# New order of the instructions of an attention and expert-layer kernel: 10 constant matmuls instead of 18, another sequence of loads, another sequence of work on every engine

### What is the reference?

```python
# _layernorm, _nan_clean, softmax as usual; x (4,512,512), ctx (4,64,512), mask (4,64)
h = _layernorm(x)
q = h @ Wq.T + bq;  k = clean(ctx) @ Wk.T + bk;  v = clean(ctx) @ Wv.T + bv
scores = clip(q @ k.T / sqrt(32), -50, 50)           # per head; masked ones -50
probs = softmax(scores) / (sum + 1e-8)
delta = clip(residual_scale, 0, 0.3) * ((probs @ v) @ Wo.T + bo)
x = x + _layernorm(delta) * ln_gamma + ln_beta
h = _layernorm(x)
logits = h @ router_w.T                              # 8 experts
gate = softmax(logits) * (one of the 2 largest)
out = x + sum_e gate[e] * (silu(h @ down_w[e].T) @ up_w[e].T)
```

### What does the change do?

Four kinds of edits, with nothing computed differently: 10 constant matmuls instead of 18 at the start of TensorE's list; a new `BANKS` table; new orders of the calls on all five engines; and a wait on the cleaned context that moves from ahead of the load of x of batch 1 to ahead of the expert weights. `weigh` has one more wait, for the clipped scores that it reads, since in the new order it may stand ahead of `sums`. The first and most telling stretches:

```diff
-WARM = 18
+WARM = 10
 # SyncE
-            def clean_wait():
+            def bv_load():
                 sp.wait_ge(ctx_ok, KC)
-
-            def bv_load():
                 sp.dma_start(bv_bc[:, :], rows(bv, P)).then_inc(bv_in, 16)

             def experts_load():
+                sp.wait_ge(ctx_ok, KC)
...
             small_load()
-            clean_wait()
             x1_load()
+            gamma_load()
+            wo_load()
+            bo_load()
+            experts_load()
             bv_load()
-            experts_load()
-            wo_load()
             load(2)
-            gamma_load()
-            bo_load()
-            hs_send(2)
             spread_out(0, 0)
             spread_in(0, 0)
+            spread_out(0, 1)
+            spread_in(0, 1)
+            hs_send(2)
             hs_fetch(2)
             load(3)
-            spread_out(0, 1)
-            spread_in(0, 1)
 # TensorE
             def weigh(b, g):
...
+                pe.wait_ge(probs_ok, KC * b + 2 * g + 2)
...
             values(0)
+            values(1)
             keys(0)
-            values(1)
             keys(1)
             hs_transpose(0, 0)
             hs_transpose(0, 1)
             values(2)
             keys(2)
+            values(3)
             hs_transpose(0, 2)
+            hs_transpose(0, 3)
             keys(3)
-            hs_transpose(0, 3)
-            values(3)
             query(0, 0)
             query(0, 1)
             query(0, 2)
             query(0, 3)
-            scores(0, 0)
             hs_transpose(1, 0)
             hs_transpose(1, 1)
+            scores(0, 0)
             hs_transpose(1, 2)
             hs_transpose(1, 3)
+            expert_means()
             scores(0, 1)
+            query(1, 0)
             sums(0, 0)
-            query(1, 0)
+            sums(0, 1)
             query(1, 1)
-            query(1, 2)
-            query(1, 3)
-            sums(0, 1)
             weigh(0, 0)
             scores(1, 0)
+            query(1, 2)
             weigh(0, 1)
-            expert_means()
+            query(1, 3)
+            sums(1, 0)
             scores(1, 1)
+            weigh(1, 0)
+            project(0, 0)
...
 # ScalarE: hs_hi(2, 0..3) from ahead of exp_scores(1, 0) to behind projected_squares(0, 0)
             query_out(1, 1)
-            query_out(1, 2)
-            hs_hi(2, 0)
-            hs_hi(2, 1)
-            hs_hi(2, 2)
-            hs_hi(2, 3)
-            query_out(1, 3)
             exp_scores(1, 0)
...
             projected_squares(0, 0)
+            hs_hi(2, 0)
+            hs_hi(2, 1)
+            x1_squares(0, 0)
 # VectorE
+            wq_low(1)
             wq_low(2)
             wq_low(3)
-            hs_lo(0, 3)
+            mask_limits()
             residual_scale()
             tile_stats(1, 0)
-            value_blocks(0)
+            hs_lo(0, 2)
+            hs_lo(0, 3)
             tile_stats(1, 1)
             tile_stats(1, 2)
             tile_stats(1, 3)
-            value_blocks(1)
             centre_wo(0)
             centre_wo(1)
+            centre_wo(2)
+            value_blocks(0)
+            value_blocks(1)
```

More of the change, by code:

```diff
@@ L660, in _ @@
             query(2, 2)
-            sums(1, 0)
-            sums(1, 1)
+            weigh(1, 1)
+            scores(2, 0)
             query(2, 3)
[L664 to L670, removed]
+            down(0, 0)
+            project(1, 0)
+            project(1, 1)
+            project(1, 2)
+            project(1, 3)
+            weigh(2, 0)
+            sums(2, 0)
+            scores(2, 1)
             query(3, 0)
             query(3, 1)
-            sums(2, 0)
-            scores(2, 1)
-            project(1, 0)
+            sums(2, 1)
             query(3, 2)
+            weigh(2, 1)
+            down(0, 1)
+            scores(3, 0)
+            down(0, 2)
             query(3, 3)
[L678 to L687, removed]
+            hid_transpose(0, 0)
             down(0, 3)
+            sums(3, 0)
             scores(3, 1)
-            sums(3, 0)
-            hid_transpose(0, 0)
             project(2, 0)
+            project(2, 1)
             sums(3, 1)
-            project(2, 1)
-            project(2, 2)
-            hid_transpose(0, 1)
             weigh(3, 0)
-            project(2, 3)
-            weigh(3, 1)
             up(0, 0)
+            up(0, 1)
             down(1, 0)
             down(1, 1)
+            hid_transpose(0, 1)
+            project(2, 2)
+            project(2, 3)
+            hid_transpose(1, 0)
+            weigh(3, 1)
+            up(0, 2)
+            up(0, 3)
+            up(1, 0)
+            up(1, 1)
             down(1, 2)
             down(1, 3)
-            up(0, 1)
-            up(0, 2)
-            up(0, 3)
             down(2, 0)
@@ L897, in _ @@
             up_high()
+            wo_high(0)
             query_out(0, 1)
+            wo_high(1)
+            wo_high(2)
             hs_norm(1, 0)
+            query_out(0, 2)
             hs_norm(1, 1)
             hs_norm(1, 2)
-            query_out(0, 2)
             hs_norm(1, 3)
             query_out(0, 3)
-            exp_scores(0, 0)
             hs_hi(1, 0)
             hs_hi(1, 1)
+            exp_scores(0, 0)
             hs_hi(1, 2)
             exp_scores(0, 1)
+            hs_hi(1, 3)
+            exp_scores(0, 2)
+            exp_scores(0, 3)
             hs_norm(2, 0)
-            hs_hi(1, 3)
+            query_out(1, 0)
             hs_norm(2, 1)
@@ L931, in _ @@
             att_hi(0, 0)
+            query_out(1, 2)
             att_hi(0, 1)
+            wo_high(3)
+            att_hi(0, 2)
+            query_out(1, 3)
+            att_hi(0, 3)
+            seed(0, 0)
             exp_scores(1, 2)
             exp_scores(1, 3)
[L935 to L944, removed]
             seed(0, 1)
@@ L947, in _ @@
             seed(0, 3)
-            query_out(2, 3)
+            projected_squares(0, 0)
+            hs_hi(2, 0)
+            hs_hi(2, 1)
+            x1_squares(0, 0)
+            projected_squares(0, 1)
+            hs_hi(2, 2)
+            hs_hi(2, 3)
+            projected_squares(0, 2)
+            projected_squares(0, 3)
+            x1_squares(0, 1)
+            hs_norm(3, 0)
+            hs_norm(3, 1)
+            att_hi(1, 0)
+            att_hi(1, 1)
+            hs_norm(3, 2)
+            hs_norm(3, 3)
@@ new lines, in _ @@
+            x1_squares(0, 2)
+            query_out(2, 0)
+            query_out(2, 1)
+            query_out(2, 2)
+            x1_out(0, 0)
+            x1_out(0, 1)
+            att_hi(1, 2)
+            att_hi(1, 3)
+            x1_squares(0, 3)
+            exp_scores(2, 0)
+            seed(1, 0)
+            seed(1, 1)
+            query_out(2, 3)
+            down_scaled(0, 0)
+            seed(1, 2)
+            x1_out(0, 2)
+            x1_out(0, 3)
+            projected_squares(1, 0)
@@ L949, in _ @@
+            exp_scores(2, 1)
+            seed(1, 3)
+            projected_squares(1, 1)
             hs_hi(3, 0)
-            projected_squares(0, 0)
+            x1_squares(1, 0)
             hs_hi(3, 1)
+            x1_squares(1, 1)
+            projected_squares(1, 2)
             hs_hi(3, 2)
             hs_hi(3, 3)
[L954 to L971, removed]
+            projected_squares(1, 3)
             exp_scores(2, 2)
             exp_scores(2, 3)
-            seed(1, 1)
-            projected_squares(1, 0)
-            seed(1, 2)
@@ L991, in _ @@
[L991 to L997, removed]
+            query_out(3, 2)
+            down_scaled(0, 1)
+            hidden_tanh(0, 0)
+            exp_logits(0, 0)
+            exp_scores(3, 0)
+            exp_scores(3, 1)
+            down_scaled(0, 2)
+            x1_out(1, 1)
+            x1_out(1, 2)
+            att_hi(2, 2)
@@ L998, in _ @@
+            query_out(3, 3)
             att_hi(2, 3)
-            down_scaled(0, 2)
+            down_scaled(0, 3)
+            hidden_tanh(0, 1)
             seed(2, 0)
+            x1_out(1, 3)
+            exp_logits(0, 1)
             exp_scores(3, 2)
-            exp_scores(3, 3)
             seed(2, 1)
             seed(2, 2)
+            exp_scores(3, 3)
+            projected_squares(2, 0)
             seed(2, 3)
             hid_hi(0, 0)
-            down_scaled(0, 3)
-            projected_squares(2, 0)
@@ L1330, in _ @@
             tile_stats(1, 3)
-            value_blocks(1)
             centre_wo(0)
             centre_wo(1)
+            centre_wo(2)
+            value_blocks(0)
+            value_blocks(1)
             tile_stats(2, 0)
             tile_stats(2, 1)
-            scale_gamma()
             tile_stats(2, 2)
-            tile_stats(2, 3)
-            clip(0, 0)
             hs_lo(1, 0)
             hs_lo(1, 1)
+            clip(0, 0)
             hs_lo(1, 2)
+            hs_lo(1, 3)
             clip(0, 1)
-            hs_lo(1, 3)
+            tile_stats(2, 3)
+            clip(0, 2)
+            clip(0, 3)
+            reciprocals(0, 0)
```

(118 more changed lines are left out.)

237 lines of the change are left out of this document (92 added, 145 removed), and 16 rows, old and new, of the table BANKS.

### What does the profiler show before the change?

One profiled execution on the slowest core, in us unless ns is written; L12 is line 12 of the kernel. 1 busy time (PEld: TensorE's weight loads), 2 busy tenths in 40 slices (PEclk: granted clock), 3 DMA queues, 4 the chain that ended last, 5 costly groups with the idle time before them and its releaser, 6 DMA issues. The chain is left out here.

```text
span 197.1 us, 3587 instructions
## 1 busy us (share of the span) xinstructions
PE 178.3 (90%) x1228; PEld 130.7 (66%) x1228; DVE 143.6 (73%) x306; ACT 112.5 (57%) x231; POOL 104.5 (53%) x157
## 2 busy tenths in 40 slices
PE   7999999399993999999599999986999999999970
PEld 7777686258832587885286876663775977888840
DVE  2867799999845894056982606789698999678991
ACT  3038537778309685175666833589554868567500
POOL 4060035499969999388694111794244872472000
PEclk9999999969998599999889999999999999999998
DMA  5994994005694326773305401553434482002337
GB/s 165 358 388 143 292 398 181 0 7 226 176 254 147 78 91 190 174 192 127 110 0 189 139 10 39 192 211 110 119 106 157 155 276 73 0 2 106 136 130 271
DMA packets 18050, 30.14 MB, mean 153 GB/s; under 512 B 3056, under 2 KB 8176, under 8 KB 17776
## 3 DMA queue, kind: packets, MB, share of 16 engines
q1 hardware_dynamic: 18032, 29.92, 46.6%
HBM read 19.95 MB, written 9.96 MB: 152 GB/s over the span
## 5 line engine op out<-in xcount | busy, mean ns | idle before, releaser
L471 PE MATMUL ps<-hst_hi,wq_hi 128*128 128x512 f32 x64 | 27.4, 428 | 0.0
L471 PE MATMUL ps<-hst_hi,wq_lo 128*128 128x512 f32 x64 | 26.4, 413 | 0.0
L471 PE MATMUL ps<-hst_lo,wq_hi 128*128 128x512 f32 x64 | 26.4, 412 | 0.0
L471 PE MATMUL ps<-wo_hi,attt_hi 128*128 128x512 f32 x64 | 26.1, 407 | 0.0
L471 PE MATMUL ps<-wo_hi,attt_lo 128*128 128x512 f32 x64 | 25.3, 395 | 0.0
L471 PE MATMUL ps<-wo_lo,attt_hi 128*128 128x512 f32 x64 | 25.2, 394 | 0.0
L1510 POOL TENSOR_TENSOR attt_lo<-wk,attt_hi 128x512 fp32r<-128x512 f32 x16 | 23.3, 1471 | 1.5 <-ACT attt_hi L802 1.5
L1506 POOL TENSOR_TENSOR xs<-xs,beta_bc 128x512 f32<-128x512 f32 x16 | 21.4, 1366 | 2.2 <-DMA beta_bc<-beta 2.2
L862 ACT ACTIVATE cen<-xs,n_sum 128x512 f32<-128x512 f32 x16 | 11.5, 721 | 15.5 <-DVE xs L1175 15.5
L1148 DVE TENSOR_SCALAR stage<-stage,exp_max 128x1024 f32<-128x1024 f32 x16 | 19.0, 1205 | 2.0 <-ACT stage L784 1.8
L765 ACT ACTIVATE hs<-xs,ln_bias,ln_rstd 128x512 f32<-128x512 f32 x16 | 12.1, 808 | 13.2 <-POOL ln_bias L1498 13.2
(11 more groups left out here) (111 smaller groups left out, 396.9 us busy)
## 6 DMA issues: line engine op xcount, KB each, us to landing
wk<-rz_scratch SPq DMA_DIRECT2D x32, 128.0 KB, 2.7
out<-xs SPq DMA_DIRECT2D x16, 256.0 KB, 2.3
xs<-x SPq DMA_DIRECT2D x3, 1024.0 KB, 7.8
x_scratch<-x_turned SPq DMA_DIRECT2D x6, 512.0 KB, 2.6
x_turned<-x_scratch SPq DMA_DIRECT2D x24, 128.0 KB, 2.7
hs_scratch<-hs_turned SPq DMA_DIRECT2D x2, 1024.0 KB, 3.8
hs<-hs_scratch SPq DMA_DIRECT2D x8, 256.0 KB, 5.2
wk<-wk_t SPq DMA_DIRECT2D x4, 256.0 KB, 5.9
```

The source lines that it names most:

```text
L471: last = pe.matmul(dst, w, m, start=start and i == 0, stop=stop and i == n - 1, skip_group_check=unseen)
```

### How long did it take before?

| what | before |
|---|---|
| median of three runs | 198.33 us |
| the profiled execution's own time | 198.77 us |
| its span in the profile | 197.1 us |
| TensorE matmul busy | 178.3 us (90%) |
| VectorE busy | 143.6 us (73%) |
| ScalarE busy | 112.5 us (57%) |
| GpSimd busy | 104.5 us (53%) |
| DMA, mean over the span | 153 GB/s |
| mean granted TensorE clock | 0.963 |

### What was expected?

TensorE was taken to bound the kernel, busy 178.3 of 197.1 us. Gains of 0.7 + 3.2 + 3.3 = 7.2 us, up to 10.6 with the clock, were cut to about 4.3: 194.0 us, range 189.0 to 199.5.

### What happened to the run time?

Faster: a run takes 6.7% less time than it did.

| what | before | after |
|---|---|---|
| median | 198.26 us (4 runs, 197.42 to 199.66) | 185.78 us (4 runs, 184.03 to 187.49) |
| span of the profiled execution | 197.1 us | 183.9 us |
| TensorE matmul busy | 178.3 us | 171.8 us |
| VectorE busy | 143.6 us | 137.5 us |
| mean granted TensorE clock | 0.963 | 1.000 |

The changed kernel takes 0.934 times the time of the kernel before, with a 95% interval of 0.923 to 0.944: 12.5 us less. Two later comparisons gave 0.933 (0.919 to 0.948) and 0.936 (0.930 to 0.943). The forecast had been 194.0 us. Some executions of every version come out more than 1.5% above its fastest; ratios and intervals leave these out, medians keep them.

The account below looks back on a forecast made before the run.

Parts of the forecast that it names:

- TensorE bounds the kernel; what can be won is idle time and low clock.: Whole kernel: TensorE busy 178.3 of 197.1 us; only its idle time and lowered-clock time behind gaps can be won.
- The start gains 0.7 us.: Start: 10 constant matmuls end near 4.5 us, but context chunks come no earlier, so about 0.7 us, not 2.7.
- its slower case: hs_lo(0, 2) and (0, 3) behind x of batch 1, moved rows later: about 204 us; slower by over 1%: 0.17.
- x of batch 1 comes 5 us earlier and fills VectorE's holes.: Batch 1: x issued about 5 us earlier, its statistics fill VectorE's earlier holes; most of a 3.2 us gap goes.
- The first gap: TensorE's 3.2 us wait for the transposes of batch 1, behind a busy VectorE; most of it expected to go.
- The gap of 3.3 us at scores(1, 0) goes, since the exponentials stand ahead of the wait for the moved rows.: At scores(1, 0), behind ScalarE: exp_scores(1, 0) now precedes the wait for batch 2's moved rows; 3.3 us goes.
- Up to 3.4 us by the clock.: Stretch at the scores(1, 0) gap: the clock's fall to 0.66 may go, costing at most 3.4 us in 10.
- Not all of it reaches the end: I keep 4.3 of 10.6 us.: Whole kernel: of 10.6 us in all, about 4.3 us kept, giving 194.0 us.
- What stood against the sum: VectorE with hardly any slack between 30 and 50 us, batch 2's rows sent later, new lists behind 70 us.
- the full sum: Whole kernel: 0.7 + 3.2 + 3.3 = 7.2 us, up to 3.4 more by the clock, 10.6 in all.
- The slower side: query(2, 0) waits, once more with a low clock, about 204 us.: At query(2, 0): waits about as long as scores(1, 0) did, 3.3 + 3.4 us; slower by over 1%: 0.17.
- the two gaps: TensorE's waits of 3.2 us for batch 1's transposes and 3.3 us at scores(1, 0), mostly and wholly to go.

### Why was the prediction right on the direction and wrong on the size?

The forecast was 194.0 us, faster; it came out at 185.78 us, faster by 12.5 us of 198.3, below the stated range. **The main cause of the gain is that TensorE's waits between 30 and 140 us went, and with them the stretches at 1.2 GHz that had followed them**: its idle time fell from 18.8 to 12.1 us, and about 5.7 us that matmuls had lost to the low clock are gone, the mean granted clock rising from 0.963 to 1.000. This needs both halves of the change. With only the old order of loads put back the kernel took 197.1 us; the kernel before with the new beginning alone (loads, constant matmuls and the lists up to query(0, 0)) took 199.4.

- **"TensorE bounds the kernel; what can be won is idle time and low clock."** Right: of the 13.2 us by which the span fell all but 0.1 are accounted for in these terms, +1.9 up to query(0, 0), -2.2 of wait and -1.3 of clock up to query(1, 0), -6.0 of wait and -4.4 of clock behind it, -1.1 in the tail.
- **"The start gains 0.7 us."** The gain was there and was lost again: the first transposes of batch 0 started 0.66 us sooner, but query(0, 0) came 1.9 us later in the profiled execution, 24.3 for 22.4 us (22.8 and 23.4 in two others), behind a wait of 2.27 us for VectorE. The prediction named the reason only as its slower case: two hs_lo calls now stand behind a wait for x of batch 1. With these calls moved ahead of the wait query(0, 0) started at 22.1 us, but VectorE took the time back later and the kernel was no faster.
- **"x of batch 1 comes 5 us earlier and fills VectorE's holes."** Not as meant: it was issued at 11.3 instead of 16.7 us, but landed 10.8 us later instead of 5.6, so at 22.1 instead of 22.3 (19.9 and 21.2 in two other executions). The first gap did shrink, from 3.2 to 1.1 us, but what the early loads bring is beta at 23.4 instead of 32.8 us and the output weights at 26.1 instead of 28.9. With gamma and beta alone moved back the kernel took 193.1 us: GpSimd waits for beta ahead of the powers of batch 1, and TensorE stood still for 4.7 us. This coupling the prediction did not see. The change makes it itself: the kernel before has these powers ahead of the additions of beta. With the old beginning and the powers ahead of beta again the kernel took 193.1 us, 5.0 less than the kernel before beside it (ratio 0.979, 0.966 to 0.992).
- **"The gap of 3.3 us at scores(1, 0) goes, since the exponentials stand ahead of the wait for the moved rows."** (The moved rows of batch 2 go out to memory and back before ScalarE reads them.) Right about the place, incomplete about the reason. With the readers of these rows put back ahead of other ScalarE work, the kernel took 196.4 us and TensorE waited 8.8 us. But in the kernel before, the exponentials moved ahead of the same wait, with VectorE's list treated likewise, gave 204.9 us: the gaps moved to sums(0, 0) and query(2, 0). The new list of TensorE has project(0, 0..3) ahead of query(2, 0), some 11 us of work that does not need the moved rows.
- **"Up to 3.4 us by the clock."** Near for the stretch that it prices, which cost 2.9 us; too small for the whole, because the stretches behind the gaps at 39.6 and 96.3 us, visible in the same profile, cost 1.3 and 1.5 more. The wait of 2.1 us at 96.3 us and that of 1.7 us at 137 us were left out of the sum too.
- **"Not all of it reaches the end: I keep 4.3 of 10.6 us."** This is the step that failed. The 6.3 us taken off had no price from any row; without them the sum gives 187.7 us, 1.9 us above the measured time. What stood against the sum was named, and the trace after answers each. VectorE was busy for 9.24 of 10 us between 30 and 40 us, and the gap there kept 1.1 us. The rows of batch 2 landed at 67.9 us instead of 58.7, and query(2, 0) at 76.2 us did not wait for them. The lists behind 70 us, feared to open waits, took TensorE's waits there from 5.2 to 1.1 us. That even the full sum comes near is in part luck: the start was 2.6 us worse than it says, and the gaps, the clock and the tail that it leaves out gave more the other way.
- **"The slower side: query(2, 0) waits, once more with a low clock, about 204 us."** It did not happen in the changed kernel. It did where the two gaps were treated in the old lists: query(2, 0) waited 4.87 us, the clock fell behind it, and that kernel took 204.9 us. Single edits could lose as much as that, 7 us, or 3 us for the powers of batch 1 ahead of beta in the changed kernel; the change re-ordered all the lists together.

What stays open: the worth of the constant matmuls (18 for 10 measured 187.3 against 186.3 us, within the intervals), how much of x's late landing is due to the loads ahead of it and how much to those behind it, and which of the calls behind 70 us, or the new table of banks, closed the waits at 96 and 137 us: neither was run alone.

### What carries over to other kernels?

Where several engines work through fixed lists, sum over all waits of the bounding engine with the low clock behind each, and do not discount the sum by feeling: ask for each wait which transfer or which head of another list ends it, and whether both halves (the load and its reader) move together. A load order is worth only what the reader's place in its list makes of it: a beginning with the early loads cost about 1 us with the old lists, and the early loads brought about 11 with the new ones, part of which is only that the new list of GpSimd needs beta early. Closing one gap alone can open a larger one; look for work that needs nothing new to stand between the request and the slow chain.

### What did the runs show of the hardware?

- TensorE's clock fell to 1.2 GHz behind gaps of 2.13, 3.23 and 3.29 us before the change, and in edited kernels behind, among others, gaps of 2.06 (old beginning, powers ahead of beta), 3.70, 4.68, 4.87, 7.11 and 8.77 us. It stayed at 2.4 GHz behind the changed kernel's gap of 2.27 us ahead of query(0, 0), and behind one of 2.06 us at the same place in another edited kernel. So gaps of about 2 us went either way, and the rows do not tell what separates the two cases.
- A load issued earlier, ahead of a burst of others, did not land as much earlier: x of batch 1 (1 MB), issued at 11.1 to 12.3 us in thirteen profiled executions, took 7.6 to 10.9 us and landed at 19.7 to 22.6 us; issued at 16.7 to 18.0 us in five others it took 5.6 to 5.8 us and landed at 22.3 to 23.6 us. Between the profiles before and after, 5.4 us of earlier issue were worth 0.2 us.
- VectorE's scalar-operand instructions on data in SBUF take longer beside GpSimd. In the changed kernel the five clips that started inside a 128x512 instruction of GpSimd, more than 0.05 us ahead of its end, took 0.96 to 1.78 us, the other eleven 0.71 to 0.76, also one that had started 0.2 us ahead of such an instruction. The same centring of 128x512 took 0.49 to 1.53 us. The rows of the clip (minimum/median/maximum in ns, first and last start) before and after:

```profile
L1148 DVE TENSOR_SCALAR stage<-stage,exp_max x16: 654/990/1812, 38.0 to 138.4; 128x1024 f32<-128x1024 f32 x16
```

```profile
L1147 DVE TENSOR_SCALAR stage<-stage,exp_max x16: 711/753/1780, 39.7 to 129.7; 128x1024 f32<-128x1024 f32 x16
```

The sixteen took 19.0 us before and 15.3 after; 3.7 of the 6.1 us by which VectorE's busy time fell are this one line. An order of calls so changes not only who waits but also how long an instruction is.
